# A graph attention layer: the row factor of batches 4 to 7 read from SBUF instead of PSUM

**Profile.** One profiled execution on the slowest core, in us unless ns is written; L12 is line 12 of the kernel. 1 busy time (PEld: TensorE's weight loads), 2 busy tenths in 40 slices (PEclk: granted clock), 3 DMA queues, 4 the chain that ended last, 5 costly groups with the idle time before them and its releaser, 6 DMA issues.

```text
span 157.4 us, 3363 instructions
## 1 busy us (share of the span) xinstructions
PE 150.5 (96%) x1319; PEld 148.9 (95%) x1319; DVE 134.7 (86%) x250; ACT 114.2 (73%) x172; POOL 59.6 (38%) x42
## 2 busy tenths in 40 slices
PE   7899999999999999999999999999999999999970
PEld 7689999999999999999999999999999999999970
DVE  1849999889998999879998999599958993899782
ACT  3079967998778769465999589696979599622191
POOL 2522321354436441742436422653441446040500
PEclk9999999999999999999999999999999999999999
DMA  5999999999999999399945999399933012300042
GB/s 155 323 413 423 423 427 414 419 423 409 426 419 398 408 425 383 134 355 419 426 169 160 387 434 412 150 335 431 388 117 135 0 53 85 133 4 0 0 186 97
DMA packets 8292, 44.45 MB, mean 282 GB/s; under 512 B 944, under 2 KB 1488, under 8 KB 4304
## 3 DMA queue, kind: packets, MB, share of 16 engines
q1 hardware_dynamic: 7632, 42.08, 66.9%
q10 hardware_dynamic: 640, 2.11, 3.8%
HBM read 39.98 MB, written 4.21 MB: 281 GB/s over the span
## 4 chain that ended last, share of the span: by engine, by line
PE 90%; DVE 4%; DMA 2%; ACT 1%; POOL 1%; issue 1%; ACTq 0%; DVEq 0%; POOLq 0%
PE acc L835 71%; PE prep L785 8%; PE prep L774 4%; PE g_row L823 2%; DMA xs<-in_x 2%; PE prep L794 1%; PE prep L814 1%; PE acc L774 1%; PE g_row L877 1%; DVE xn L529 1%; DVE xn L694 1%; POOL rstd L272 1%; ACT y L467 1%; PE prep L835 1%; DVE num L673 1%; DVE y L687 1%
## 5 line engine op out<-in xcount | busy, mean ns | idle before, releaser
L835 PE MATMUL acc<-v,weights 128*128 128x129 f32 x1008 | 117.8, 276 | 0.2 <-DVE weights L573 0.2
L835 PEld LDWEIGHTS acc<-v,weights 128*128 128x128 f32 x1008 | 115.2, 192 | 0.6 <-DVE weights L573 0.4
L565 DVE SCALAR_TENSOR_TENSOR weights<-g_row,q_wide,edges 128x1024 f32<-128x1024 f32 x63 | 77.8, 1273 | 8.9 <-ACT g_row L381 8.1
L387 ACT ACTIVATE edges<-adj_cols 128x2048 bf16<-128x2048 int32 x30 | 55.8, 1899 | 0.5 <-issue 0.5
L277 POOL TENSOR_TENSOR v<-wh,b_wide 128x1032 f32<-128x1032 f32 (+2 forms) x9 | 15.3, 1695 | 31.2 <-ACT b_wide L364 27.8
L289 POOL TENSOR_TENSOR res<-ey,xs 128x1024 f32<-128x1024 f32 x7 | 16.6, 2368 | 24.7 <-DVE ey L593 24.7
L272 POOL TENSOR_TENSOR rstd<-var,neg_half 128x8 f32<-128x8 f32 (+1 forms) x9 | 13.5, 1503 | 17.3 <-DVE var L515 17.3
L283 POOL TENSOR_TENSOR y<-num,rden 128x1024 f32<-128x1024 f32 x7 | 13.3, 1896 | 16.5 <-DVE rden L589 16.5
L529 DVE SCALAR_TENSOR_TENSOR xn<-xs,stats,rstd 128x128 f32<-128x128 f32 x64 | 18.0, 352 | 0.3 <-POOL rstd L272 0.3
L510 DVE BATCH_NORM_STATS2 stats<-xs 128x6 f32<-128x256 f32 x32 | 11.5, 418 | 3.5 <-DMA xs<-in_x 3.5
L345 ACT ACTIVATE wh<-prep 128x390 f32<-128x390 f32 (+1 forms) x24 | 10.3, 456 | 4.7 <-PE prep L785 4.7
(11 more groups left out here) (78 smaller groups left out, 85.6 us busy)
## 6 DMA issues: line engine op xcount, KB each, us to landing
adj_cols<-in_adj_turned SPq DMA_DIRECT2D x31, 1024.0 KB, 12.2
xs<-in_x SPq DMA_DIRECT2D x7, 512.0 KB, 6.6
out<-res SPq DMA_DIRECT2D x7, 512.0 KB, 3.0
g_wide<-g_rows ACTq DMA_DIRECT2D x4, 512.0 KB, 4.6
adj_cols<-in_adj_turned SPq DMA_DIRECT2D x2, 512.0 KB, 6.3
xs<-in_x SPq DMA_DIRECT2D x2, 256.0 KB, 2.9
out<-xn SPq DMA_DIRECT2D x2, 192.0 KB, 2.9
w_all<-in_params SPq DMA_DIRECT2D x1, 129.0 KB, 4.0
```

Source lines behind the costliest of these rows:

```text
L387: nc.scalar.activation(edges[:, 2 * c:2 * c + 2], adj_cols[:, slot], ACT.Relu, scale=LARGE).then_inc(edges_ready, 1)
L565: nc.vector.scalar_tensor_tensor(weights[:, jt], g_row[:, :], q_col[:, n % 2, jt:jt + 1], edges[:, jt], ALU.max, ALU.min).then_inc(weighte ...
L835: return nc.tensor.matmul(bank_of(i, n), weights[:, jt, i * P:(i + 1) * P], v[:, n % 2, jt], start=jt == 0 and opens_bank(i, n), stop=jt = ...
```

**Starting point.**

| | before |
|---|---|
| median of 3 runs | 160.79 us (159.32 to 161.09) |
| the profiled execution, time / span | 159.17 us / 157.4 us |
| TensorE busy, matmuls / weight loads | 150.5 us (96%) / 148.9 us (95%) |
| VectorE busy | 134.7 us (86%) |
| ScalarE busy | 114.2 us (73%) |
| GpSimd busy | 59.6 us (38%) |
| mean DMA rate | 282 GB/s |
| granted clock of TensorE | 1.0 |

**Reference program.**

```python
h = jnp.maximum(_layernorm(x, axis=-1), 0.0)
Wh = jnp.einsum('bni,oi->bno', h, W)
si = Wh @ a1
sj = Wh @ a2
e = leaky_relu(si[:, :, None] + sj[:, None, :], negative_slope=0.2)
attention = softmax(jnp.where(adj > 0, e, NEG_INF), axis=-1)
out = x + elu(jnp.einsum('bij,bjo->bio', attention, Wh))
```

**Change tried.**

`g_wide` becomes two tiles of 4 KB in each partition, used in turn. For batches 4 to 7 the weightings take the row factor from the tile in which the broadcast landed, and wait for the DMA (`g_spread`) instead of for the copy (`g_filled`). `copy_factor` and its place in ScalarE's order go. The broadcast of batch n waits until the weightings of batch n - 2 are done, where it waited for the copy of batch n - 1 before. Batches 0 to 3 stay as they were.

```diff
-        g_wide = sb("g_wide", [P, N])
+        g_wide = sb("g_wide", [P, 2, N])
...
             def spread_factor(n):
                 act.wait_ge(g_written, 16 * (n - SPREAD + 1))
-                act.wait_ge(g_filled, n)
-                act.dma_start(g_wide[:, :], g_rows[n].to_broadcast([P, N])).then_inc(g_spread, 16)
-
-            def copy_factor(n):
-                act.wait_ge(g_spread, 16 * (n - SPREAD + 1))
-                act.wait_ge(weighted, TILES * n)
-                nc.scalar.activation(g_row[:, :], g_wide[:, :], ACT.Copy).then_inc(g_filled, 1)
+                act.wait_ge(weighted, TILES * (n - 1))
+                act.dma_start(g_wide[:, n % 2], g_rows[n].to_broadcast([P, N])).then_inc(g_spread, 16)
...
-                if n + 1 >= SPREAD:
-                    copy_factor(n + 1)
...
             def edge_weights(n, jt):
+                row = g_row if n < SPREAD else g_wide[:, n % 2]
                 if jt == 0:
-                    dve.wait_ge(g_filled, n + 1)
+                    if n < SPREAD:
+                        dve.wait_ge(g_filled, n + 1)
+                    else:
+                        dve.wait_ge(g_spread, 16 * (n - SPREAD + 1))
...
-                nc.vector.scalar_tensor_tensor(weights[:, jt], g_row[:, :], q_col[:, n % 2, jt:jt + 1],
+                nc.vector.scalar_tensor_tensor(weights[:, jt], row[:, :], q_col[:, n % 2, jt:jt + 1],
                                                edges[:, jt], ALU.max, ALU.min).then_inc(weighted, 1)
```

**After the run.** Run time went up by 5.5%.

| | before | after |
|---|---|---|
| median, 4 runs each | 160.30 us (159.32 to 161.09) | 168.78 us (167.88 to 170.18) |
| ratio, 95% interval | | 1.0548 (1.0479 to 1.0618) |
| the profiled execution, time / span | 159.17 / 157.4 us | 170.18 / 168.3 us |
| weightings of batches 4 to 7, mean | 1.27 us | 1.82 us |
| TensorE, matmuls, share of the span | 96% | 91% |

Some executions of a kernel take over 1.5% longer than its fastest; the ratios leave them out, the medians and ranges do not.

What follows compares the result with a forecast made beforehand. The prediction took TensorE to bound the kernel from start to end where the change acts. 160.79 us minus one 0.2 us wait, or nothing, gave 160.6 us, range 159.2 to 161.7 us.

Steps and rivals of the forecast that it cites:

- TensorE bounds the kernel, and the copies lie off its path: TensorE's multiplications run without a gap there; ScalarE's four copies of 1.03 us and VectorE's 8.1 us waits are off-path.
- The weightings keep their length or lose 0.05 us: VectorE's weightings of batches 4 to 7: same length or up to 32 times 0.05 us less, off the path.
- The freed time turns into longer waits: VectorE and ScalarE: time freed by dropping the copies becomes longer waits; the end gains 0.2 us or nothing.
- The way to the other side: collisions with GpSimd lengthen the weightings to about 1.9 us, 164 us: Weightings reading both operands from SBUF collide with GpSimd, about 1.9 us, delaying TensorE: 164 us; over 1% slower: 0.06.

**Why the prediction was wrong.**

The main cause: with the row in SBUF, the weighting has two tensors in SBUF, the row and the edges, and such an operation of VectorE and an operation of GpSimd shut each other out. The mean weighting of batches 4 to 7 went from 1.27 to 1.82 us, because 11 of the 32 ran into a GpSimd operation and took 2.27 to 3.38 us, and the kernel from 160.30 to 168.78 us. With the row in the same SBUF tile but the other tensor in PSUM, GpSimd's work whole, the weightings took 1.27 us and the kernel 159.52 us; with both in SBUF but GpSimd's division, residual and scaling cut to an eighth of their columns, they took 1.33 us and the kernel 161.01 us.

This is what the Trainium skill states in "SBUF — State Buffer": by its section "Who interferes with whom" a VectorE instruction with two SBUF inputs contends with a GpSimd instruction that reads SBUF, and by its section "Summary: rules for kernel authors" the second of the two to be issued is fully blocked until the first finishes. The trace agrees: the 11 weightings that met a running GpSimd operation ended 1.07 to 1.09 us after it did. GpSimd operations that only write SBUF were not tried.

Point by point, the forecast was 160.6 us, no change that can be measured:

- *TensorE bounds the kernel, and the copies lie off its path.* Right for the kernel before. With everything of the change but the read the kernel took 159.12 us, and with one tensor in PSUM and the copies gone 159.52 us, both level with the 159.66 us of the kernel before that was run beside them. That the copies' removal brings nothing was right as well.
- *The weightings keep their length or lose 0.05 us.* This step failed. It rested on another VectorE operation of the same shape with its tensors in SBUF, the last step of the ELU, which took 1.22 us. But that one could not show a collision: GpSimd's residual waits for its result, seven times in seven and never for less than 1.24 us, so GpSimd stood idle while it ran (its waits are below). The length of an operation that runs while the other engine is idle was taken as the price for one that runs beside it.
- *The freed time turns into longer waits.* Failed with it. VectorE got 8.1 us of waits back and lost 32 times 0.55, or 17.6 us. The rest, 9.5 us, is close to how much later VectorE's last operation starts in the profiled executions: 163.33 instead of 154.37 us, 8.96 us. (The span of these two grew by 10.9 us; the other 2.0 us lie in the last store, which landed 3.9 instead of 1.9 us after its issue.) TensorE, which had lost 0.2 us to the weightings, lost 4.5 us there, and 2.1 and 1.7 us to VectorE's maxima and normalisations that came late.
- *The way to the other side: collisions with GpSimd lengthen the weightings to about 1.9 us, 164 us.* This was the mechanism, and 1.9 against a mean of 1.82 us was near. The chance of 0.06 given to a time over 1% slower was too low, and the price of 164 us too small: no sum was made of the longer weightings against VectorE's 8.1 us of waits. At 1.9 us, 32 times 0.63 us less 8.1 us would have been 12.1 us, which makes some 172 us of 160.30 us.

The trace of the kernel before held the evidence. GpSimd's residual waits for the last step of the ELU (us, times, longest):

```profile
POOL res L289 <- DVE ey L593: 24.7, 7, 7.0
```

The timeline of GpSimd and VectorE around 77 us, where a normalisation (`xn`, with tensors in SBUF alone) follows weightings that read PSUM:

```profile
76.18 1.91 POOL L277 TENSOR_TENSOR v<-wh,b_wide 128x1032 f32<-128x1032 f32 x1 [4.34 <-ACT b_wide L364]
...
76.38 1.27 DVE L565 SCALAR_TENSOR_TENSOR weights<-g_row,q_wide,edges 128x1024 f32<-128x1024 f32 x1
77.57 0.67 DVE L529 SCALAR_TENSOR_TENSOR xn<-xs,stats,rstd 128x128 f32<-128x128 f32 x1
```

The weighting from PSUM runs wholly beside GpSimd's `v` in its usual 1.27 us. The first normalisation meets the end of `v`, at 78.09 us, and takes 0.67 us, where the mean one takes 0.35 us; it ends 0.15 us after `v`. It lost some 0.3 us, and none of the other 63 took over 0.42 us; the 11 weightings of 1,024 columns that met GpSimd after the change lost 1.0 to 2.1 us each.

**What to carry to other kernels.**

Before an operand of a VectorE operation moves from PSUM to SBUF, count how many of its tensors then lie in SBUF and which GpSimd operations run at that time; a copy to PSUM on an engine off the path can be what keeps the two engines apart. Take the price from an operation that the trace shows running beside GpSimd, not from one that GpSimd waits for. And set the added time of all repetitions against the slack of that engine, even where another engine bounds the kernel: here 17.6 us against 8.1.

**What the runs showed of the hardware that was not expected.**

The blocked time shows in no list of waits; it is inside the length of the blocked operation. A weighting of 1.27 us was recorded with 2.92 us where it met GpSimd's division, and the profile gave VectorE as 90% busy where it was 86% before. Both engines pay: GpSimd's division took 2.83 us instead of 1.90 us when it was issued 0.16 us after a weighting had begun, and GpSimd was busy 69.1 us in all, against 59.6 us before, for the same work.
